# Rows of ones by a DMA from a small tile, and epsilon as the square root's bias, in an attention and expert layer

## The diff under test

The rows of ones in the key stack (2 partitions, 16 heads x 1024 columns) were set by one GpSimd memset. Now GpSimd sets a tile of 2 x 1024 ones early on, and one DMA, ahead of that of Wo in the same queue, copies it to all 16 heads. VectorE no longer adds epsilon to the variances: the square root reads the variances with a stride and adds epsilon as its bias, from a tile that GpSimd sets first. The three semaphores that go with this replace the one before, and the wait of the first scores on the rows of ones counts a DMA's 16.

```diff
-        veps = sb("veps", [P, T])
+        eps = sb("eps", [P, 1])
+        ones_row = sb("ones_row", [MR - KR, S], BF16)
...
@@ sync
                 sp.dma_start(b_raw[:, a], B[:, a * P:(a + 1) * P, :].rearrange("e p r -> p e r"))\
                   .then_inc(l_w["b"], 16)
+            sp.wait_ge(s_ones, 1)
+            sp.dma_start(stack["k"][KR:MR, :, :], ones_row[:].unsqueeze(1).broadcast_to([MR - KR, H, S]))\
+              .then_inc(s_kone, 16)
             sp.dma_start(w_raw["wo"], Wo.rearrange("(a p) c -> p a c", p=P)).then_inc(l_w["wo"], 16)
@@ gpsimd
+            nc.gpsimd.memset(eps[:], EPS).then_inc(s_eps, 1)
             nc.gpsimd.memset(ident[:], 0.0).then_inc(s_ident0, 1)
             pool.wait_ge(s_ident0, 1)
             nc.gpsimd.affine_select(out=ident[:], in_=ident[:], compare_op=ALU.not_equal, fill=1.0, base=0,
                                     pattern=[[-1, P]], channel_multiplier=1).then_inc(s_ident, 1)
+            nc.gpsimd.memset(ones_row[:], 1.0).then_inc(s_ones, 1)
             nc.gpsimd.memset(causal[:], 0.0).then_inc(s_const0, 1)
...
-            pool.wait_ge(s_prio, 1)
-            nc.gpsimd.memset(stack["k"][KR:MR, :, :], 1.0).then_inc(s_kone, 1)
-            pool.wait_ge(s_kone, 1)
             nc.gpsimd.memset(v_aug[:, :, :, DH:VW], 0.0).then_inc(s_vone, 1)
@@ scalar
             def std_of(j):
-                act.wait_ge(s_veps, j + 1)
-                nc.scalar.activation(std[:, j * HB:(j + 1) * HB], veps[:, j * HB:(j + 1) * HB], ACT.Sqrt)\
-                  .then_inc(s_std, 1)
+                if j == 0:
+                    act.wait_ge(s_eps, 1)
+                act.wait_ge(s_mv, j + 1)
+                nc.scalar.activation(std[:, j * HB:(j + 1) * HB], mv[:, j * HB:(j + 1) * HB, 1], ACT.Sqrt,
+                                     bias=eps[:, 0:1]).then_inc(s_std, 1)
@@ vector
                 for t in ts:
                     last = nc.vector.bn_aggr(mv[:, t, :], stats[:, t, :])
-                link(last)
-                r = slice(j * HB, (j + 1) * HB)
-                nc.vector.tensor_scalar_add(veps[:, r], mv[:, r, 1], EPS).then_inc(s_veps, 1)
+                last.then_inc(s_mv, 1)
                 if j == 0:
                     dve.wait_ge(l_bkq, 32)
                     nc.vector.tensor_scalar_mul(half_bias["k"][:], bias_k[:], SCALE)
                     nc.vector.tensor_scalar_mul(half_bias["q"][:], bias_q[:], SCALE).then_inc(s_bias, 1)
@@ tensor
-                    pe.wait_ge(s_kone, 1)
+                    pe.wait_ge(s_kone, 16)
```

More of the change, by code:

```diff
@@ L440, in layer_kernel @@
         s_kone = sem("s_kone")
-        s_veps = sem("s_veps")
+        s_eps = sem("s_eps")
+        s_ones = sem("s_ones")
+        s_mv = sem("s_mv")
         s_std = sem("s_std")
```

## The program it belongs to

```python
xn = _layernorm(x, axis=-1)                 # (x - mean) / sqrt(var + 1e-05)
# attention on xn
Q = (X @ Wq.T + bq).reshape(B, S, H, d_head) * scale
K = (X @ Wk.T + bk).reshape(B, S, H, d_head) * scale
V = (X @ Wv.T + bv).reshape(B, S, H, d_head)
scores = jnp.where(causal, einsum('bqhd,bkhd->bhqk', Q, K), -inf)
out = einsum('bhqk,bkhd->bqhd', softmax(scores), V).reshape(B, S, D) @ Wo.T + bo
# experts on xn
probs = softmax(x_flat @ Wr.T + br)
h = einsum('nd,erd->ner', x_flat, A)
y = einsum('ner,eor->neo', h, B) / 64
ffn = y[chosen expert] * max(probs)
return x + out + ffn
```

## Baseline

| what | value |
|---|---|
| median of 3 runs | 235.66 us |
| runs | 232.29, 235.66, 236.18 us |
| span of the profiled execution | 233.1 us |
| TensorE (PE) busy | 193.1 us, 83% |
| VectorE (DVE) busy | 165.7 us, 71% |
| ScalarE (ACT) busy | 106.8 us, 46% |
| GpSimd (POOL) busy | 45.8 us, 20% |

### Profiler output for the unedited kernel

One profiled execution on the slowest core, in us unless ns is written; L12 is line 12 of the kernel. 1 busy time (PEld: TensorE's weight loads), 2 busy tenths in 40 slices (PEclk: granted clock), 3 DMA queues, 4 the chain that ended last, 5 costly groups with the idle time before them and its releaser, 6 DMA issues.

```text
span 233.1 us, 3484 instructions
## 1 busy us (share of the span) xinstructions
PE 193.1 (83%) x1204; PEld 99.7 (43%) x1204; DVE 165.7 (71%) x461; ACT 106.8 (46%) x159; POOL 45.8 (20%) x61
## 2 busy tenths in 40 slices
PE   1004869867699798888999999999999999999954
PEld 1004649743355353444434544244444332564432
DVE  2999897889678738988798788877888877001312
ACT  2003546221355354102963368637565687466620
POOL 8992660000002113000002200120011201322400
PEclk9999999999779979999999999999999999999975
DMA  5940059997837544000000000000000000000202
GB/s 181 300 107 0 0 183 266 319 213 237 230 104 212 135 153 122 0 0 1 3 0 0 4 1 0 1 4 0 0 3 3 0 6 0 1 3 0 90 3 90
DMA packets 18241, 17.34 MB, mean 74 GB/s; under 512 B 3560, under 2 KB 17200, under 8 KB 18224
## 3 DMA queue, kind: packets, MB, share of 16 engines
q1 hardware_dynamic: 18224, 17.12, 26.1%
HBM read 9.71 MB, written 7.34 MB: 73 GB/s over the span
## 4 chain that ended last, share of the span: by engine, by line
PE 62%; DVE 21%; DMA 8%; issue 4%; ACT 3%; SPq 1%; POOLq 0%; POOL 0%; DVEq 0%
PE bank L1046 15%; PE bank L962 14%; PE st L1032 12%; PE bank L851 6%; PE bank L946 5%; DVE masked L789 5%; DVE veps L694 5%; PE bank L1017 3%; DMA q_stack<-stack_scratch 3%; DVE pm L787 2%; DMA q_stack<-mrow 2%; DMA x_sb<-in_L_attn_X 1%; PE bank L995 1%; DMA stack_scratch<-parts 1%; DVE rest L718 1%
## 5 line engine op out<-in xcount | busy, mean ns | idle before, releaser
L662 ACT ACTIVATE prob<-st 128x1024 f32<-128x1024 f32 (+3 forms) x96 | 73.6, 812 | 47.6 <-PE st L1032 47.5
L789 DVE CUSTOM_DVE_ANT_0 masked<-bank,causal 128x128 bf16<-128x128 f32 (+3 forms) x128 | 60.0, 484 | 9.9 <-PE bank L962 9.4
L962 PE MATMUL bank<-k_stack,q_stack 96*128 96x512 bf16 (+3 forms) x192 | 56.0, 338 | 8.1 <-DVE pm L789 4.3
L787 DVE TENSOR_REDUCE pm<-bank 128x1 f32<-128x512 f32 x64 | 44.0, 688 | 14.4 <-PE bank L962 13.7
L576 POOL TENSOR_SCALAR_AFFINE_SELECT prob<-prob 128x512 f32<-128x512 f32 x32 | 20.3, 635 | 168.3 <-ACT prob L662 168.3
L1032 PE MATMUL st<-q_stack,k_stack 98*128 98x512 bf16 (+3 forms) x192 | 43.3, 331 | 1.4 <-DMA q_stack<-mrow 1.4
L1046 PE MATMUL bank<-prob,v_aug 128*32 128x512 f32 (+3 forms) x384 | 41.1, 503 | 0.2 <-POOL prob L576 0.2
L962 PEld LDWEIGHTS bank<-k_stack,q_stack 96*128 96x128 bf16 x192 | 16.3, 98 | 54.3 <-DVE pm L789 33.0
L1032 PEld LDWEIGHTS st<-q_stack,k_stack 98*128 98x128 bf16 x192 | 17.3, 98 | 11.5 <-DMA q_stack<-mrow 1.6
L946 PE MATMUL bank<-b_T,hmT 128*128 128x256 f32 x64 | 17.0, 387 | 0.0
L851 PE MATMUL bank<-a_T,xnT 128*128 128x512 f32 x48 | 16.0, 454 | 0.6 <-ACT parts L605 0.6
(11 more groups left out here) (98 smaller groups left out, 201.0 us busy)
## 6 DMA issues: line engine op xcount, KB each, us to landing
stack_scratch<-parts SPq DMA_DIRECT2D x8, 384.0 KB, 3.5
k_stack<-stack_scratch SPq DMA_DIRECT2D x4, 768.0 KB, 5.7
q_stack<-stack_scratch SPq DMA_DIRECT2D x4, 768.0 KB, 6.4
stack_scratch<-parts SPq DMA_DIRECT2D x8, 256.0 KB, 3.6
x_sb<-in_L_attn_X SPq DMA_DIRECT2D x2, 512.0 KB, 4.9
stack_scratch<-parts SPq DMA_DIRECT2D x8, 128.0 KB, 4.3
out_dram<-x_sb SPq DMA_DIRECT2D x4, 256.0 KB, 2.1
prob<-in_L_ffn_A SPq DMA_DIRECT2D x1, 512.0 KB, 6.7
```

Source lines behind the costliest of these rows:

```text
L662: nc.scalar.activation(prob[:, s % NP, 2 * hp:2 * hp + 2, 0:w], st[hp][:, :, 0:w], ACT.Exp)\
L787: nc.vector.reduce_max(pm[:, u % 2, 0, h, b:b + 1], src[:, 0:w], AX.X).then_inc(mx_taken, 1)
L789: nc.vector.tensor_tensor_reduce(out=masked[:, i % 2, 0:w], in0=src[:, 0:w], in1=causal[:, HALF - w:HALF], scale=1.0, scalar=LOW, op0=ALU. ...
L962: nc.tensor.matmul(mx_bank[i % 2][:, 0:w], stack["q"][0:KR, hh, qb * P:(qb + 1) * P], stack["k"][0:KR, hh, k0:k0 + w], start=True, stop=Tr ...
```

## Timing with the edit

The kernel now needs 3.6% less time.

| what | before | after |
|---|---|---|
| median of runs | 235.69 us (4 runs, 232.29 to 236.18) | 225.7 us (4 runs, 224.68 to 227.19) |
| ratio, with its 95% interval | 1 | 0.964 [0.9537, 0.9743] |
| span of the profiled execution | 233.1 us | 222.8 us |
| VectorE busy | 165.7 us | 153.6 us |
| GpSimd busy | 45.8 us | 32.2 us |

The kernel is 3.6% faster, by 10.0 us in the medians and 10.3 us in the two profiled spans. Single executions of one kernel differ by some microseconds with the granted clock that they meet, and the ratios leave the disturbed ones out.

What follows compares the result with a forecast made beforehand. The prediction took a chain of dependent steps, not a full engine, to bound the kernel where the change acts. Returns of 8.5 and about 0.95 us sum to 9.4: 235.66 - 9.4 = 226.2 us, range 222.5 to 229.5.

Steps and rivals of the forecast that it cites:

- The first term: Start of the kernel, VectorE: without add and long memset, half-bias products end near 8.5 instead of 16.99, returning 8.5 us.
- the half-bias products start when their biases land: Start of the kernel, VectorE: the products wait for their biases until 8.34 us and should end near 8.5.
- the square root no longer bounds the start: Start of the kernel: the half-bias products, waiting for biases until 8.34 us, bound the start instead of the root.
- The second term: First half's four normalisations: 2.33 us beside a GpSimd memset against 1.38 in the second half, returning about 0.95 us.
- The carrying through to the end: From the normalised rows to the kernel's end: nearly all of the 9.4 us should reach the end.
- the stack's transfers as the later condition: After the earlier rows: part of the gain may be lost where these transfers become the later condition; no size given.
- The rival of the prediction: TensorE: clock stays at some 0.77 for 50 us more, adding 11.5 us, ending near 238 us; chance of slower 0.02.

## Looking back

### Why the prediction was right, and which of its terms were off

The prediction gave 226.2 us (222.5 to 229.5), by a return of 9.4 us; measured were 225.7 us, a return of 10.0 us. The mechanism held, and that the number came so close is in part luck: one term was too small, some lead was lost on the way, and some came in late. The measured return is itself not that exact: thirteen more executions of the kernel before, beside the experiments, have a median of 234.05 us (232.04 to 236.03), and against these 225.7 us would be 8.35 us less.

**Main cause.** GpSimd's one memset of ones, 13.75 us long, held VectorE's epsilon add on four numbers per partition for 10.82 us, until 16.98 us, and with it the normalised rows for which TensorE waited. With that memset replaced by a small one (0.94 us) and a DMA, and epsilon left on VectorE, the add took 0.17 us and the kernel 226.39 us, against 225.7 us with the whole change. With only the add removed, the next small operation in VectorE's list, the scaling of the key bias (half-bias product), was held in its place until 17.01 us, and the kernel took 233.34 us against 234.05 us beside it. With the same memset merely cut into 16, the add took 0.56 us and the kernel 228.92 us. So it is the length of the single GpSimd instruction that counted, not the add and not the amount of GpSimd's work.

The Trainium skill, "SBUF — State Buffer", section "Who interferes with whom", says that GpSimd and VectorE share a pair of ports, which the one that comes first keeps for its whole instruction, and that a VectorE operation of one input outside the two-port modes does not meet it. The traces fit both: the add ended with the memset, 16.98 and 16.95 us, and the statistics beside it took 1.41 us, against 1.40 without it. In which mode the held operations ran no row shows.

**The first term, 8.5 us for the add and the half-bias products behind it, was 0.9 too small and had a bound left out.** The normalisations began at 8.28 us instead of 17.66, which is 9.38 sooner. The prediction let the half-bias products start when their biases land, at 8.34 us as before, and end near 8.5. In the changed kernel they started at 7.62 and ended at 7.86; the other 0.2 us came from the short steps behind them. Their start lay between 6.86 and 10.46 us in the six traces of this study, so it is not a fixed point. The prediction also said that the square root no longer bounds the start. That is only just so: ScalarE's table load of 1.28 us, which stood at 0.80 us before, now follows the statistics at 6.24, so the root ends at 7.83 us, level with the products at 7.86. Where the biases landed at 6.86 us, VectorE waited 0.75 us for the root. So the kernel with epsilon as a bias saves an add of 0.17 us and has this load at the edge of the chain.

**The second term, 0.95 us for the four normalisations, was right:** they took 1.38 us instead of 2.33, since GpSimd's other memset now ends before them.

**The carrying through to the end was right in sum and not in its course.** The prediction let nearly all of the return reach the end. The lead was 10.34 us at the first transposes of rows and 9.20 us at the first transposes of row maxima, of which these are the lines before and after:

```profile
59.14 0.39 PE L987 MATMUL bank<-ident_bf,mpart 128*8 128x128 bf16 x4 [0.72 <-ACT parts L605]
```

```profile
49.94 0.39 PE L992 MATMUL bank<-ident_bf,mpart 128*8 128x128 bf16 x4 [0.72 <-ACT parts L612]
```

In between, the first products for the keys took 2.90 us instead of 1.62, and the chain of waits ran through TensorE's products, where in the kernel before it ran through the query stack's way through DRAM. The slow products were not the whole cause: with TensorE kept busy ahead of them they took 1.61 us, and the row maxima came at 50.05 us all the same. There the query stack was the later condition again, and TensorE waited 1.67 us for it. Its two transfers took 11.50 us (24.03 to 35.53) instead of 10.35 (34.28 to 44.63). So two paths ended nearly together, and shortening one left the other; why the transfers took longer is open.

**The last 1.1 us of the span's lead came in behind the row maxima, and the clock is only part of it.** Some 0.5 us came between ScalarE's first two copies of row maxima, where the changed kernel needed 14.92 us instead of 15.40. The lines show the second copy, TensorE's wait for a transfer of row maxima into the query stack, and the third copy, before and after:

```profile
74.97 0.57 ACT L612 COPY mrow<-bank 8x512 bf16<-8x512 bf16 x1 [0.33 <-PE bank L987]
...
80.58 1.40 PE L1032 MATMUL st<-q_stack,k_stack 98*128 98x512 bf16 x4 [1.39 <-DMA q_stack<-mrow]
...
105.66 0.57 ACT L612 COPY mrow<-bank 8x512 bf16<-8x512 bf16 x1 [7.36 <-PE bank L987]
```

```profile
65.28 0.57 ACT L619 COPY mrow<-bank 8x512 bf16<-8x512 bf16 x1 [0.33 <-PE bank L992]
...
71.70 1.04 PE L1037 MATMUL st<-q_stack,k_stack 98*128 98x512 bf16 x4 [2.22 <-DMA q_stack<-mrow]
...
95.28 0.57 ACT L619 COPY mrow<-bank 8x512 bf16<-8x512 bf16 x1 [7.37 <-PE bank L992]
```

Between these two copies the changed kernel needed 30.00 us and the kernel before 30.69. TensorE was busy for 24.61 us at a granted clock of 1.00, against 26.14 at 0.94, which gave 1.53 us; the longer wait for the transfer took 0.83 of them back. That wait is a loss of the kind that the prediction named, the stack's transfers as the later condition. With only the add removed, in a kernel that starts as late as before, the same work took 28.60 us at the same clock of 1.00, with a wait of 0.83 us. Why the wait grew is open.

The rival of the prediction, a longer low clock after an earlier start, did not show in the traced execution of the changed kernel: the granted clock between 60 and 90 us was 1.00, where it had been 0.77 and 0.89. That does not hold for every early start. With only the memset replaced, the rows reached TensorE nearly as early (9.99 us) and the clock was 0.77, 0.89 and 0.88 in the three windows from 45 to 90 us; the work between the two copies took 32.66 us there. The median of that kernel was still 226.39 us.

### What to carry to other kernels

Look for a tiny VectorE operation with a duration out of all proportion, and for the GpSimd instruction that ends with it: the remedy is to shorten, move or cut that instruction, since taking the small operation away only passes the wait to the next one of its kind. A fill over few partitions and many columns keeps GpSimd long for few bytes: here 13.75 us for 2 x 16384 bfloat16, against 1.80 us for 128 x 2048 float32 in the same kernel. A short row and a DMA that repeats it did the same work here with 0.94 us of GpSimd. When a long wait at the start is removed, list what becomes the next bound there, transfers and table loads too, before taking the whole wait as gained.

### What the hardware showed that was not expected

The moved table load: in the three kernels whose square root took epsilon as a bias and waited for the new semaphores ScalarE's table load of 1.28 us stood behind the statistics (6.22 to 6.37 us), and at 0.80 us in the three that kept the add. Which of the two, the bias or the waits, moved it was not tried apart.

Six products of one shape took 2.90 us at 13.30 us and 1.63 us at 22.03 us in one execution of the changed kernel, with a granted clock of 1.00 in the rows of both stretches. The trace's own list of clock changes tells them apart: its first entry, the step to the full clock, stands at 19.2 us, and the rows count the time ahead of it as 1.00 for want of an entry. Six products of this shape that ran across that moment, from 18.06 us, took 2.17 us. In all six traces the first products for the keys took 2.90 us ahead of that step and 1.61 to 1.63 us behind it. The step came 9.5 us after the first transposes of rows in the changed kernel, 7.1 us after them with only the memset replaced, and 3.0 to 3.3 us after them in the four others, among them the kernel before, where TensorE had paused 13.87 us, and the one with the pause of 3.35 us mostly filled. What made it late in the first two is open. The Trainium skill, "TensorE: Matmul & The Clock Gate", Part 1, gives an idle engine 1.2 GHz and a busy one 2.4 GHz; the ratio of the two durations, 1.8, is near to that of the levels.
